# Copying the second expert weights of each tile on ScalarE instead of VectorE

## The edit

The pair's `fc2_now` is copied by ScalarE with an activation of kind Copy. It stands at the end of ScalarE's step, after the scaled result, and waits for `fc2_done`. ScalarE has registers of its own for the experts' numbers and loads a pair of them from `job_exp` ahead of the copies. VectorE's copy goes; VectorE still reads the same numbers for the first weights. The copies for the first pair move too.

```diff
@@ ScalarE
                     for v in range(2):
                         last = nc.scalar.activation(yj[:, r, v, :], y_b[:, 1 - q, v, :], ACT.Copy, scale=xj[:, r, v, D:D + 1])
                     last.then_inc(s["yj_ready"], 1)
+                if real(k + 1):
+                    need(act, s["fc2_done"], k)
+                    pick2(*turn(g, n + 1), 1 - q)
+
+            experts_too = pair_registers(act, "second")
+
+            def pick2(g, r, q):
+
+                fetch_pair(act, experts_too, job_exp, g, r)
+                for v in range(2):
+                    e = held(act, experts_too[r][v], NE - 1)
+                    last = nc.scalar.activation(fc2_now[:, q, v, :], fc2T[:, bass.ds(e * (2 * D), 2 * D)], ACT.Copy)
+                last.then_inc(s["fc2_picked"], 1)
 
             act.wait_ge(s["consts_ready"], CONSTS)
             act.wait_ge(s["list_ready"], 3)
+            act.wait_ge(s["fc_put"], 12)
+            act.wait_ge(s["tail_stored"], 16 * (NE + 1))
+            pick2(0, 0, 0)
@@ VectorE
                 if real(k + 2):
                     pick(*turn(g, n + 2), q)
-                if real(k + 1):
-                    pick2(*turn(g, n + 1), 1 - q)
-
-            def pick2(g, r, q):
-                for v in range(2):
-                    e = held(dve, experts_of[r][v], NE - 1)
-                    last = nc.vector.tensor_copy(fc2_now[:, q, v, :], fc2T[:, bass.ds(e * (2 * D), 2 * D)])
-                last.then_inc(s["fc2_picked"], 1)
...
-            dve.wait_ge(s["tail_stored"], 16 * (NE + 1))
             for k in range(2):
                 pick(0, k, k)
-            pick2(0, 0, 0)
```

## The program it belongs to

```python
def _L0_ffn_ref(x, router_w, router_b, fc1_w, fc1_b, fc2_w, fc2_b):
    logits = jnp.einsum('btd,ed->bte', x, router_w) + router_b
    topk_val, topk_idx = jax.lax.top_k(logits, 2)
    weights = jax.nn.softmax(topk_val, axis=-1)
    cw = jnp.einsum('btk,btke->bte', weights, jax.nn.one_hot(topk_idx, 8))
    h = jnp.einsum('btd,efd->btef', x, fc1_w) + fc1_b
    h1, h2 = jnp.split(h, 2, axis=-1)
    a = jax.nn.silu(h1) * h2
    y = jnp.einsum('bteh,edh->bted', a, fc2_w) + fc2_b
    return jnp.einsum('bted,bte->btd', y, cw)
```

## Where the time went without the edit

| what | value |
|---|---|
| time, median of 3 | 751.04 us |
| the profiled execution: its own time, its span | 750.85 us, 748.7 us |
| busy share of the span: PE, DVE, ACT, POOL | 86%, 75%, 55%, 64% |
| last stage without `combine`: from one pair's first product (L1269, psA) to the next | 2.90 us (523.06 to 525.96) |
| last stage with `combine`: the same point of the pattern 8 pairs later (L492) | 25.85 us (632.54 to 658.39), 3.23 us a pair |
| `combine`: its two instructions (L1020, L1022) | 0.81 us, 0.82 us |
| last stage, first product and last scatter begin | 473.01 us, 731.74 us |
| granted TensorE clock, 480 to 720 us | 1.00 |

### One profiled run, no edit

One profiled execution on the slowest core, in us unless ns is written; L12 is line 12 of the kernel. 1 busy time (PEld: TensorE's weight loads), 2 busy tenths in 40 slices (PEclk: granted clock), 3 DMA queues, 4 the chain that ended last, 5 costly groups with the idle time before them and its releaser, 6 DMA issues.

```text
span 748.7 us, 17459 instructions
## 1 busy us (share of the span) xinstructions
PE 640.2 (86%) x4785; PEld 570.4 (76%) x4785; DVE 558.5 (75%) x2173; ACT 411.2 (55%) x988; POOL 482.7 (64%) x526
## 2 busy tenths in 40 slices
PE   2559699999999999999997632799999999999980
PEld 2448588788888888888875532799999899898980
DVE  3464979898889989899954452487788788888872
ACT  1135477786677787777774312455555454545440
POOL 3011125877777877777877776277778777787773
PEclk9998899999999999999999657799999999999995
DMA  4700000111111111100311112233354645455542
GB/s 103 211 23 1 21 21 26 33 53 52 50 45 35 45 52 48 52 25 24 92 34 33 35 41 66 70 96 88 96 167 134 181 143 167 144 158 163 145 146 89
DMA packets 75934, 60.03 MB, mean 80 GB/s; under 512 B 11602, under 2 KB 69460, under 8 KB 75892
## 3 DMA queue, kind: packets, MB, share of 16 engines
q1 hardware_dynamic: 52756, 33.23, 16.7%
q0 software_dynamic: 12416, 21.20, 8.4%
q10 hardware_dynamic: 10720, 5.11, 2.3%
HBM read 32.15 MB, written 27.28 MB: 79 GB/s over the span
## 4 chain that ended last, share of the span: by engine, by line
PE 32%; POOL 28%; issue 14%; DVE 9%; ACT 3%; DMA 2%; DVEq 1%; POOLq 0%; SPq 0%; ACTq 0%
POOL yrows L492 13%; POOL xrows L444 9%; PE psC L1075 5%; PE psC L1068 5%; PE psB L1269 3%; PE psA L1269 3%; PE psC L1280 3%; POOL turns L490 2%; POOL rstd_2h L432 2%; PE psB L1216 2%; DVE stats L745 2%; ACT n L514 1%; PE psA L1051 1%; PE psB L1110 1%; PE psB L1163 1%
## 5 line engine op out<-in xcount | busy, mean ns | idle before, releaser
L444 POOL DMA_INDIRECT xrows<-n3x,slot_i x160 | 179.4, 1121 | 53.3 <-issue 39.1
L492 POOL DMA_INDIRECT yrows<-n3x,hidT x164 | 172.2, 1050 | 37.8 <-issue 25.6
L675 ACT ACTIVATE n3x<-attn,hidT 128x128 f32<-128x128 f32 x164 | 56.9, 394 | 99.9 <-DVE attn L988 99.9
L1068 PE MATMUL psC<-x1T,w 128*128 128x320 f32 x256 | 91.2, 462 | 6.5 <-ACT hidT L523 3.1
L1280 PE MATMUL psC<-tail,srcT 128*128 128x128 f32 x656 | 89.1, 279 | 6.4 <-DVE srcT L982 6.4
L1269 PE MATMUL psA<-km,fc_now 128*128 128x128 f32 x656 | 89.3, 280 | 1.9 <-issue 1.4
L1280 PEld LDWEIGHTS psC<-tail,srcT 128*128 128x128 f32 x656 | 79.6, 191 | 11.0 <-DVE srcT L982 10.1
L1269 PE MATMUL psB<-km,fc_now 128*128 128x128 f32 x656 | 87.5, 277 | 0.0
L982 DVE TENSOR_TENSOR srcT<-psB,xin 128x512 f32<-128x512 f32 x82 | 56.2, 685 | 38.8 <-ACT xin L667 20.7
L1269 PEld LDWEIGHTS psA<-km,fc_now 128*128 128x128 f32 x656 | 80.5, 193 | 5.2 <-issue 4.0
L1075 PE MATMUL psC<-w,hidT 128*128 128x128 f32 x640 | 83.2, 278 | 0.0
(11 more groups left out here) (212 smaller groups left out, 1314.3 us busy)
## 6 DMA issues: line engine op xcount, KB each, us to landing
hidT<-xrows SPq DMA_DIRECT2D x164, 65.0 KB
xin<-in_x SPq DMA_DIRECT2D x16, 375.0 KB
rk_qm<-yrows SPq DMA_DIRECT2D x8, 512.0 KB
rq_at<-yrows SPq DMA_DIRECT2D x8, 512.0 KB
yrows<-n3x,hidT POOLq DMA_INDIRECT x164, 2.5
xrows<-n3x,slot_i POOLq DMA_INDIRECT x160
out<-n ACTq DMA_DIRECT2D x8, 256.0 KB
out<-x1T ACTq DMA_DIRECT2D x8, 256.0 KB
```

The costliest lines, as they stand in the source:

```text
L444: pool.indirect_dma_start(xrows[:, :], bass.IndirectOffsetOnAxis(slot_i[0:n, par, k, t:t + 1], 0), n3x[0:n, par, k, t, :], None, compute_o ...
L492: pool.indirect_dma_start(yrows[:, :], bass.IndirectOffsetOnAxis(xj[:, r, v, D + 1:].bitcast(i32), 0), yj[:, r, v, :], None, compute_op=AL ...
L675: last = nc.scalar.activation(yj[:, r, v, :], y_b[:, 1 - q, v, :], ACT.Copy, scale=xj[:, r, v, D:D + 1])
L1068: nc.tensor.matmul(psC[:, n % 2, 0:HALF], w1[:, (n // 2) * 128:(n // 2 + 1) * 128], x1T[:, (n % 2) * HALF:(n % 2 + 1) * HALF], start=True, ...
```

## Timing with the edit

Run time went up by 4.3%.

The kernel after took 783.2 us (median of 4 runs, 780.89 to 785.41), against 750.98 us for the kernel before on the same chip: a ratio of 1.043, 95% interval 1.041 to 1.045. That is 32.2 us more.

A forecast was written before the change was run, and what follows sets the result against it. It took the closed ScalarE-VectorE chain, lengthened by copies and register read to about 3.6 us a pair, to bound the last stage: 17 us plus 21 us, 38 us in all, gave 789 us; it predicted 788 us, 766 to 803.

The forecast's parts named there:

- TensorE's pace of 2.90 us a pair: Last stage without `combine`: TensorE, busy 40.00 of 40 us, set 2.90 us a pair; the lengthened chain would make it 3.6.
- The chain's length: Gate, product, bias, scaled result, next gate: 2.6 us before the change, 3.7 us with the copies inside, perhaps 3.6.
- The exposed register read: Ahead of ScalarE's copies, not hidden because ScalarE always waits just before: the scaled result lasts 0.95 us rather than 0.69.
- a hidden read: Case of ScalarE's register read ahead of the copies being hidden: a pair takes 3.4 us, the kernel about 773 us.
- The split of the loss: Last stage: 24 pairs from 2.90 to 3.6 us give 17 us, 58 pairs from 3.23 to 3.6 give 21 us.
- with `combine` VectorE was short of time before: Last stage, kernel before: `combine` adds 1.63 us in four pairs to VectorE's already full list, so 3.23 us a pair.
- `combine` then fits beside the chain: Last stage after the change: VectorE has 1.1 us free in each pair, so `combine` fits beside the chain.
- TensorE keeps its full clock: Last stage after the change: TensorE, at 2.9 of 3.6 us a pair, should keep its full clock.

## Afterwards

### Why the prediction was right

It gave 788 us (766 to 803), slower, and the kernel took 783.2 us. The cause that it named is the one that the runs show: **the copies stand, with their register read, in a closed chain between ScalarE and VectorE (gate L667, product L982, bias L988, scaled result L675, next gate), and lengthen it from about 2.4 us to 3.1 us and more. With ScalarE's same copies moved out of that chain, into the time in which it waits for the bias, the kernel took 747.9 us, where the same four buffer places with the copies in the old position took 781.9 us.** Point by point:

- TensorE's pace of 2.90 us a pair is lost to the chain: right. Without `combine` a pair took 3.08 us in the median.
- The chain's length, forecast at 3.6 to 3.7 us: too long. Each link was shorter than forecast, the first by only 0.01 us, the two copies most of all. Measured in one pair, gate to product 0.61 us (forecast 0.62), product to bias 0.61 (0.68), bias to scaled result 0.51 (0.61), scaled result to copies 0.74 (0.95), copies to gate 0.63 (0.85): 3.10 us. For scaled result and copies the forecast took durations for distances. Two instructions of one engine overlap in the profile, so a pair of copies with a recorded duration of 0.72 us sets its follower back by 0.63 us.
- The exposed register read, priced at 0.26 us a pair: right in kind and about right in size. The trace has scaled result to copies at 0.63 to 1.00 us, and 0.60 us once the read was moved ahead of the wait for the bias; that alone brought the kernel from 783.2 to 763.5 us, 0.24 us for each of 82 pairs, while the forecast had 773 us for a hidden read. Every fourth time the three output transfers stand behind the read as well: they began 1.08 us after the scaled result, and 0.47 us after it once the read was moved. How much of the 19.7 us this is was not measured apart.
- The split of the loss, 17 us in the 24 pairs without `combine` and 21 us in the 58 with it: this step missed, though its sum of 38 us came near the measured 32.2 us. `combine` lengthens a gap for the first time at the 28th. The first 27 gaps from one gate's start to the next lost 5.6 us and the other 54 lost 26.5 us. Two errors nearly cancelled, and that the sum came so near is luck: the chain was forecast 0.5 us too long, and the long gap of every fourth pair was left out, so that pairs with `combine` took 3.73 us (eight in 29.80 us) and not 3.6.
- That with `combine` VectorE was short of time before, hence 3.23 us a pair: wrong as a reading of the kernel before. VectorE was busy for 33.57 of 40 us there, so its list was not full, and the forecast's own terms (2.90 us and a quarter of 1.63 us) make 3.31 and not 3.23 us. The gaps were 5.5 to 5.9 us once and 2.3 to 2.5 us three times, not an even 3.23. Taking 0.5 us a pair of copies off VectorE, with ScalarE's copies outside of the chain, brought 3.2 us in all (751.1 to 747.9). The long gap holds `combine` on VectorE and the issue of three output transfers on ScalarE (1.50 us), one after the other in the chain.
- That `combine` then fits beside the chain: nearly right. Beside the copies it delays the product by 0.4 us. What does not fit are the output transfers, which the forecast did not see. With them issued by SyncE the kernel after fell by 25.4 us to 757.8 us, and the kernel before only by 8 us to 743.0 us (one run). The chain had slack before the change that absorbed part of them, and has none after it.
- That TensorE keeps its full clock: nearly. Between 480 and 740 us the granted clock was 1.00 in nearly all stretches of 4 us. From 594 to 598 us it was 0.58 and from 670 to 674 us 0.61, the lower level of 1.2 GHz for most of the time, behind waits of TensorE of 1.37 and 1.62 us; eight products took 1.90 us instead of 1.06 to 1.13. Behind a like wait of 1.35 us at 653 us the clock stayed at 1.00, so such a wait alone does not bring it down. It cost little: the gaps from gate to gate in and right behind the two stretches were 3.07 and 3.21 us, and 3.50, 3.30 and 3.08 us, where the same places of the pattern take 3.08 and 3.07, and 3.50, 3.30 and 3.07 us elsewhere. The long gap after the first stretch was 0.3 us longer than its like; whether the clock did that is not shown.

### What to carry to other kernels

Before moving work to an engine that is half idle, follow the loop of waits through it and add up start-to-start distances: idle time between two waits of a closed chain is no free time, unless the work can be put exactly there, which here took two more places for the copied weights. Here the same instructions on the same engine cost 30.8 us or gained 3.2 us, by their place in the list. Put register reads ahead of the wait that precedes their user, and look at what else stands in that engine's list (transfer issues above all) once the slack is gone.

### What the runs showed of the hardware

- A read of two registers occupied ScalarE's sequencer for about 0.50 us and began only once the scaled result ahead of it had begun, 0.11 us after it, though ScalarE had been idle for 0.79 us before. Moved ahead of that wait in the list, it was hidden, and the copies began 0.60 us behind the scaled result.
- A transfer issued from ScalarE took 0.33 to 0.71 us of its sequencer, three of them together 1.50 us in one group of the kernel before and 1.77 us in one of the kernel after, and the activation behind them in the list began only once the third was through (in the kernel after 0.10 to 0.54 us later). An activation ahead of them in the list could still run meanwhile: in the kernel before the second scaled result began at 647.26 us, 0.10 us after the first issue.
- An addition of one element on GpSimd, 0.18 us in the pairs around it, took 0.79 us when it began 0.06 us after VectorE's first `combine` instruction. The Trainium skill ("SBUF — State Buffer", section "Who interferes with whom") lets the second of such a pair wait for the first; the trace agrees, as the addition ended at 647.06 us, 0.03 us after that VectorE instruction, from 646.21 us on and 0.82 us long, had ended.
- The chain that ended last runs along one of several chains of nearly the same length. From 575 to 650 us it had GpSimd's scatters at 57.3% in the kernel before, yet moving three transfers from ScalarE's list to SyncE's made that kernel 8 us faster, with the scatters still at 56.8%. In the kernel after, where one chain was clearly the longest, it named that one (gate, register read, bias, copies, transfers), and beside it VectorE's own register read, which ran while the bias did.
